# A graph network with an attention block: destination numbers in one transfer, and b3 loaded and added later

## The diff under test

The destination numbers of the last sixteen chunks came in four transfers: fifteen whole chunks, and three pieces that fill up the last one. Now numpy lays them out as sixteen rows, ahead of the launch, and one transfer brings them. The load of b3 (256 numbers, repeated on 128 partitions) moves from batch 1 to batch 21, behind the load of the third layer's weights. GpSimd's addition of b3 leaves the loop of the layernorm and gets one of its own behind it. VectorE's residual addition waits for its own triple of x plus b3 and no longer for all of them.

```diff
--- before.py
+++ after.py
@@ -109,7 +109,7 @@
         step(t, t % unroll, t // unroll)
 
 
-def build(nc, x, dst, edges, first_w, later_w, third_w, b3, w_fx, b_fx, w_x, b_x, w_slice, b_slice,
+def build(nc, x, dst, dst_last, edges, first_w, later_w, third_w, b3, w_fx, b_fx, w_x, b_x, w_slice, b_slice,
           w_q, w_k, w_v, w_out, b_out, temperature, out):
     N, F = x.shape
     E = edges.shape[0]
@@ -435,15 +435,7 @@
             def rest_of_dst():
                 sp.dma_start(dst_two[0:FOURS - TWOS, :], dst[TWOS * CHUNK_EDGES:E_LAST].rearrange(
                     "(c e) -> c e", e=CHUNK_EDGES)).then_inc(dst_in, 16)
-                sp.dma_start(dst_few[0:FEW - 1, 0:LAST_EDGES], dst[E_LAST:E_TAIL].rearrange(
-                    "(c e) -> c e", e=LAST_EDGES)).then_inc(dst_in, 16)
-
-                row = dst.rearrange("(a e) -> a e", a=1)
-                tail = E - E_TAIL
-                ends = TAIL_GROUPS * LAST_GROUP
-                sp.dma_start(dst_few[FEW - 1:FEW, 0:tail], row[:, E_TAIL:E]).then_inc(dst_in, 16)
-                sp.dma_start(dst_few[FEW - 1:FEW, tail:ends], row[:, E - (ends - tail):E]).then_inc(dst_in, 16)
-                sp.dma_start(dst_few[FEW - 1:FEW, ends:LAST_EDGES], row[:, E - (LAST_EDGES - ends):E]).then_inc(dst_in, 16)
+                sp.dma_start(dst_few[0:FEW, 0:LAST_EDGES], dst_last).then_inc(dst_in, 16)
 
             def tail_chunk(s, done):
                 whole = E_TAIL + TAIL_WHOLE * LAST_GROUP
@@ -471,7 +463,6 @@
                     for a, n in LAST_PARTS:
                         sp.dma_start(x_sb[a:a + n, TILES - 1, :], x[(TILES - 1) * P + a:(TILES - 1) * P + a + n, :]
                                      ).then_inc(x_tail_in, 16)
-                    sp.dma_start(b3_bc, b3.rearrange("(a n) -> a n", a=1).broadcast_to([P, F])).then_inc(b3_in, 16)
                 if what == "x" and before(b, TRIPLES):
                     if past(b, 1):
                         sp.wait_ge(x_in, b * 16)
@@ -482,6 +473,8 @@
                     sp.dma_start(first_sb[:, 0:KF * F], third_w).then_inc(w3_in, 16)
                 if isinstance(b, int) and b == 3:
                     sp.dma_start(later_sb, later_w).then_inc(later_in, 16)
+                if isinstance(b, int) and b == 2 * X_TRIPS + 1:
+                    sp.dma_start(b3_bc, b3.rearrange("(a n) -> a n", a=1).broadcast_to([P, F])).then_inc(b3_in, 16)
 
             run_batches(sp, batch)
 
@@ -618,17 +611,17 @@
 
 
             def add_b3(i, n):
-                pool.wait_ge(xn1_ready, i * X_TILES + n)
                 pool.tensor_tensor(tiles_of(i * X_TILES, n), tiles_of(i * X_TILES, n),
                                    b3_bc.unsqueeze(1).broadcast_to([P, n, F]), ALU.add).then_inc(xb3_ready, 1)
 
             ln_triple(0, X_TILES)
-            pool.wait_ge(b3_in, 16)
             with pool.Fori(1, TRIPLES) as i:
                 ln_triple(i, X_TILES)
-                add_b3(i - 1, X_TILES)
             ln_triple(TRIPLES, 1)
-            add_b3(TRIPLES - 1, X_TILES)
+            pool.wait_ge(b3_in, 16)
+            pool.wait_ge(xn1_ready, TILES)
+            with pool.Fori(0, TRIPLES) as i:
+                add_b3(i, X_TILES)
             add_b3(TRIPLES, 1)
 
             pool.wait_ge(win_psum, CHUNKS)
@@ -930,7 +923,7 @@
             dve.wait_ge(lowest_ready, 2 * len(L1_RUNS) + 1)
             dve.tensor_reduce(lowest[:, :], steps_of, AX.X, ALU.add).then_inc(h1e_added, 1)
             dve.wait_ge(h1e_added, 1)
-            dve.wait_ge(dst_in, 16 * 5)
+            dve.wait_ge(dst_in, 16 * 2)
             relative(FOURS - TWOS, base_two, dst_two, rel_two, 0)
             relative(FEW, base_few, dst_few[:, 0:LAST_EDGES], rel_few, 1)
             dve.wait_ge(agg_clear, 3)
@@ -993,6 +986,7 @@
 
             def residual(step, i, n, bank):
 
+                dve.wait_ge(xb3_ready, i + 1)
                 dve.wait_ge(l3_psum, step + 1)
                 add_l3(i, n, bank).then_inc(x2_ready, 1)
 
@@ -1022,7 +1016,6 @@
                     dve.wait_ge(h1x_ready, 2 * (TRIPLES + 1))
                     add_h1e(L1_AT[b], bank_of(b))
                 if isinstance(b, int) and b in L3_AT:
-                    dve.wait_ge(xb3_ready, TRIPLES + 1)
                     residual(L3_AT[b], L3_AT[b], X_TILES, bank_of(b))
                 if h == 0:
                     n_regs = UNROLL * groups
@@ -1664,10 +1657,14 @@
     edges = np.asarray(inputs['edge_attr_256'])
     two, four = TWOS * P * SUBTILES, FOURS * P * SUBTILES
     last = four + (TRIPS * UNROLL - 1 - FOURS) * LAST_P * SUBTILES
+    dst = np.asarray(inputs['dst'])
+    rows = LAST_P * SUBTILES
+    ends = -(-(len(dst) - last) // (LAST_P * ROWS_PER_PART)) * LAST_P * ROWS_PER_PART
+    few = np.concatenate([dst[four:], dst[len(dst) - (ends - (len(dst) - last)):], dst[len(dst) - (rows - ends):]])
     w1, w2 = np.asarray(inputs['L0_gnn_W1']), inputs['L0_gnn_W2']
     half = w1.shape[0] // 2
     laid = {
-        'x': inputs['x'], 'dst': inputs['dst'],
+        'x': inputs['x'], 'dst': dst, 'dst_last': few.reshape(-1, rows),
         'edges': np.concatenate([chunk_rows(edges[:two], 2, P), chunk_rows(edges[two:four], CHUNK_GROUPS, P),
                                  chunk_rows(edges[four:last], CHUNK_GROUPS, LAST_P), edges[last:]]),
         'first_w': np.concatenate([by_partition(w1[:half]), by_partition(inputs['L0_gnn_b1']),
```

## The computation

```python
x = x + gnn(layernorm(x), edge_attr, dst)      # x: 6250 x 256, edges: 100000 x 256, float32, dst sorted
x = x + ffn(layernorm(x))                      # attention over 64 slices, 8 heads

def gnn(v, edge_features, dst):
    aggr = segment_sum(edge_features, dst, num_segments=6250)
    h = relu(concat([v, aggr], -1) @ W1 + b1)
    h = relu(h @ W2 + b2)
    return h @ W3 + b3
```

## The kernel as it stood

| what | value |
|---|---|
| time, median of 3 runs | 614.66 us (613.57 to 614.98) |
| profiled execution: its own time | 614.99 us |
| profiled execution: span | 613.2 us |
| TensorE (matmul) busy | 585.9 us, 96% |
| VectorE busy | 375.6 us, 61% |
| ScalarE busy | 349.9 us, 57% |
| GpSimd busy | 227.6 us, 37% |
| chain that ended last | TensorE 77%, DMA 15% |

### Profiler output for the unedited kernel

How to read it: one execution, slowest core, us unless ns; L and a number is a source line. 1 busy time by engine, 2 the same in 40 slices (tenths; PEclk the granted TensorE clock), 3 DMA queues, 4 the chain that set the end, 5 groups by cost and what they waited for, 6 DMA issues and landing times.

```text
span 613.2 us, 11235 instructions
## 1 busy us (share of the span) xinstructions
PE 585.9 (96%) x3335; PEld 343.3 (56%) x3335; DVE 375.6 (61%) x1044; ACT 349.9 (57%) x498; POOL 227.6 (37%) x291
## 2 busy tenths in 40 slices
PE   5789999989999999999999999999999998999998
PEld 2455555645655555454668543433343434888886
DVE  6845545435667656646466898988888886322222
ACT  5245656623121221322225799989999975777773
POOL 4345565600000000000034566776666663695000
PEclk7699999999999999999999999999999999999999
DMA  8999999999999999999212467646556553011112
GB/s 325 402 414 402 420 417 419 399 401 371 383 355 368 392 366 375 372 383 352 78 46 55 70 115 112 113 93 120 110 110 115 111 113 68 27 77 77 77 77 84
DMA packets 101853, 140.47 MB, mean 229 GB/s; under 512 B 82763, under 2 KB 83745, under 8 KB 89141
## 3 DMA queue, kind: packets, MB, share of 16 engines
q1 hardware_dynamic: 101669, 139.72, 67.7%
q10 hardware_dynamic: 144, 0.26, 0.2%
HBM read 114.29 MB, written 6.40 MB: 197 GB/s over the span
## 4 chain that ended last, share of the span: by engine, by line
PE 77%; DMA 15%; DVE 2%; issue 1%; SPq 1%; ACT 1%; POOL 1%; ACTq 0%; DVEq 0%; POOLq 0%
DMA ring_mem<-edges_in 14%; PE ps L1636 14%; PE ps L1294 13%; PE ps L1540 12%; PE ps L1549 11%; PE ps L1414 7%; PE ps L1329 7%; PE ps L1335 7%; PE ps L1324 2%; PE ps L1406 1%; SPq L429 1%; DMA big<-side 1%; ACT ring_mem L790 1%; DVE ring_mem L1170 0%; DVE ring_mem L1172 0%
## 5 line engine op out<-in xcount | busy, mean ns | idle before, releaser
L1041 DVE TENSOR_TENSOR big<-big,ps 128x64 f32 x319 | 70.7, 222 | 96.8 <-PE ps L1324 49.7
L1294 PE MATMUL ps<-ring_mem,side 128*32 128x256 f32 (+1 forms) x1596 | 102.5, 395 | 15.6 <-DMA ring_mem<-edges_in 15.6
L1540 PE MATMUL ps<-side,ring_mem 128*128 128x512 f32 x196 | 93.7, 600 | 2.4 <-ACT ring_mem L790 2.4
L1294 PEld LDWEIGHTS ps<-ring_mem,side 128*32 128x32 f32 (+1 forms) x1596 | 51.1, 112 | 51.0 <-issue 26.2
L1636 PE MATMUL ps<-side,ring_mem 128*128 128x256 f32 x360 | 77.9, 379 | 0.0
L1636 PEld LDWEIGHTS ps<-side,ring_mem 128*128 128x128 f32 x360 | 68.4, 190 | 9.3
L735 ACT ACTIVATE side<-ps 128x512 f32<-128x512 f32 (+1 forms) x50 | 25.5, 511 | 81.2 <-PE ps L1294 81.2
L674 POOL TENSOR_TENSOR ring_mem<-ring_mem 128x512 f32<-128x512 f32 x48 | 61.2, 1275 | 28.8 <-DVE ring_mem L1184 28.8
L872 ACT ACTIVATE ring_mem<-big 128x1024 uint16 (+1 forms) x45 | 60.6, 1356 | 15.7 <-PE ps L1636 15.7
L635 POOL MEMSET ring_mem<- 128x128 f32 x1 | 0.2, 205 | 176.7 <-PE ps L1294 176.7
L1540 PEld LDWEIGHTS ps<-side,ring_mem 128*128 128x128 f32 x196 | 34.1, 189 | 53.3 <-issue 27.2
(11 more groups left out here) (144 smaller groups left out, 832.2 us busy)
## 6 DMA issues: line engine op xcount, KB each, us to landing
ring_mem<-edges_in SPq DMA_DIRECT2D x99, 1024.0 KB, 7.9
x_sb<-x_in SPq DMA_DIRECT2D x16, 384.0 KB, 5.7
result<-x_sb SPq DMA_DIRECT2D x16, 384.0 KB
ring_mem<-ring_mem SPq DMA_TRANSPOSE x49, 2.4
big<-side SPq DMA_TRANSPOSE x49, 3.1
side<-later_w_in SPq DMA_DIRECT2D x1, 512.0 KB, 7.6
ring_mem<-edges_in SPq DMA_DIRECT2D x2, 256.0 KB, 5.0
ring_mem<-L_ffn_W_x_in SPq DMA_DIRECT2D x2, 256.0 KB, 3.0
```

The costliest lines, as they stand in the source:

```text
L1041: dve.tensor_tensor(win, win, found[:, :, q * WINDOW:(q + 1) * WINDOW], ALU.add).then_inc(groups_added, 1)
L1294: return mm(ps[q * WINDOW:(q + 1) * WINDOW, SUM_BANKS[h], col:col + F], lhsT=hot[0:parts, h * 2 + j, t, :], rhs=ring8[0:parts, h * 2 + j, ...
L1540: last = mm(ps[:, s % 2, :], lhsT=xn_t[:, s % 2, k, :], rhs=wc[:, k, :], start=(k == 0), stop=(k == KF - 1))
```

## Timing with the edit

Run time went up by 1.2%.

The changed kernel takes 620.72 us (median of 4 runs, 619.71 to 623.40) against 614.12 us for the kernel before (four runs here, one more than in the table above): 6.6 us more, a ratio of 1.0115 with a 95% interval of 1.0087 to 1.0142. The forecast was 613.8 us and at most 615.2 us.

What follows compares the result with a forecast made beforehand. The prediction took transfers of edge chunks to bound the kernel until about 133 us and TensorE's matmuls after. Savings of 0.45 us (b3) and 0.4 us (three small transfers), together 0.85 us, gave 613.8 us, range 612.6 to 615.2.

Steps and rivals of the forecast that it cites:

- The moved parts should cost nothing: GpSimd's sixteen additions (29 us) and the b3 load queued near 130 us: both ready before the residual at 154.5 us, cost nothing.
- The strongest way to end slower: After 130 us: late b3 delays next batch's edges, GpSimd's additions slow VectorE's one-hot work until TensorE waits; 615.9 us.
- both terms: Edges delayed by b3 near 130 us, and VectorE's one-hot work slowed by GpSimd's additions; together 615.9 us.
- The gain of 0.85 us at the start: Early transfers: 0.45 us from moving b3's load, 0.4 us from three fewer small transfers, passing to the end unchanged.
- the window from 15 to 17 us: Transfers at the tail of x: b3's load shares this window, 355 GB/s against 422 before; moving it wins 0.45 us.
- b3 late in the queue delays the edges: Transfer queue near 130 us: b3 delays the next batch's edge chunks; part of the slower case of 615.9 us.
- TensorE sets the pace after 133 us, without a gap: From about 133 us the chain is matmuls without a gap, so the 0.85 us should reach the end unchanged.

## Review

### Why the prediction was wrong

**The main cause: back-to-back additions on GpSimd, put where VectorE had no time to spare.** In their own loop behind the later load of b3, the additions ran without a pause from 140.8 to 171.7 us, and VectorE's comparisons for the one-hot matrices, both of whose operands are in SBUF, took 1654 ns each in place of 416. VectorE fell behind; the addition that takes up the first layer's matmuls of batch 26 came 3.1 us after TensorE had done them. TensorE waited 3.22 us for it and then ran eight matmuls in 5.37 us in place of 3.63. This is 3.22 + 1.74 = 4.96 us of the 6.6 us lost. Holding the loop back to 140 us with b3 loaded early, so with that one thing late, gave 621.57 us against 614.04 before; spreading the same additions over the batches, with b3 still loaded late, gave 614.33 us against 614.80.

The Trainium skill, "SBUF — State Buffer", sections "Who interferes with whom" and "Summary: rules for kernel authors", states that a VectorE instruction with two SBUF inputs contends with a GpSimd instruction that reads SBUF, not with one that only writes it, and that the later one waits for the other's end. The traces agree on each point: 1654 ns beside additions, at most 426 ns beside forty memsets that, put in the additions' place, kept GpSimd about as busy, and, with or without GpSimd, 221 ns for additions of sums with one operand in PSUM and 414 ns for statistics with their one operand in SBUF. The waiting can be read from single instructions of the changed kernel: beside an addition that ran 1.82 us from 154.01 us, a comparison that began at 154.62 us took 1.49 us, so it ended 0.28 us after the addition did. The longest comparison took 2.05 us, which is no more than one addition (1.84 us) and a comparison of its own (0.42 us).

Point by point:

- *"The moved parts should cost nothing": wrong, and the step that failed.* I had looked at whether GpSimd had time (it had) and whether x plus b3 would be ready (it was). What the additions do to VectorE's instructions beside them I had put at nothing in the sum, and I had not looked at VectorE's own time. Before, each addition lay between two rounds of the layernorm, while the transfers set the pace. With b3 loaded early and the additions back to back from 123 to 153 us the comparisons took 1.64 us as well, and the kernel 614.28 us: the lag was absorbed, but for 0.30 us. From 154 us on, residual additions (0.95 us) and statistics (1.5 us a triple) come on top, VectorE has no gap left, and the lag is still there when batch 26 does a first-layer step whose result the second layer needs in the very next batch. That the place decides is shown by the times; that it does so through these instructions is read from the timelines and was not tried by itself.
- *The strongest way to end slower, that late edges and slowed one-hot work make TensorE wait, 615.9 us: right in its second half, too small.* The slowed comparisons and the waiting TensorE are what happened. Late edges were not needed: with b3 loaded early and only the loop late, the loss was all there (621.57 us). I gave both terms together about 1.2 us, and the wait with the slower matmuls behind it cost 4.96 us. The slowing itself could have been read before: the slowest comparison in the trace of before took 1176 ns against a median of 418, and two of them that began at 28.38 us, beside an addition that ran 1.81 us from 27.46 us, took 1.51 us in place of about 0.74.
- *The gain of 0.85 us at the start: wrong.* I had handed slow windows to the transfers that lay near them. b3 itself, issued at 6.20 us, landed only 12.4 us later, behind the window from 15 to 17 us that I had given it. With b3 and three small transfers gone, the window from 7 to 9 us moved 233 GB/s (253 before), and those from 15 to 19 us 377 and 390 (355 and 396 before). With only the destination numbers in one transfer and the wait per triple, the kernel took 614.33 us against 614.80, ratio 0.9999 (0.9972 to 1.0026). What was taken out is not what mainly makes those windows slow; what does stays open.
- *b3 late in the queue delays the edges: not shown as a loss of time.* From the end of batch 20's sums to the third layer of batch 23 took 17.80 us before and 17.79 us with load and additions back at their old place; with the late load it took 18.65 us in the changed kernel, 19.34 with the additions spread, 19.39 without them and 18.39 with memsets in their place. But with the load early and the additions held back to 140 us it took 19.26 us, so the load can't be told from what else moves the edges there. The times of the three kernels with the late load and no back-to-back additions show 0.4 to 2.0 us more than before (ratios 1.0006, 1.0009 and 1.0032, the first two with intervals that hold 1).
- *TensorE sets the pace after 133 us, without a gap: right for the kernel before, not for the changed one.* There the chain still holds the landing of an edge chunk, 11.53 us from 140.44 us, and then the standstill. Behind it the matmuls do set the pace, which is why nothing of the loss was given back: the chain is 6.5 us late at 186 us (186.15 against 179.63) and 6.6 us at 532 us (532.40 against 525.82).

Of the 6.5 us between the two profiles, 4.96 are the standstill and the slower matmuls behind it, 0.85 are the longer way from batch 20 to batch 23, and 0.7 are there at 134 us already. Batch 20's sums ended anywhere from 131.05 to 134.44 us in the eight profiles, in no order that the differences between the kernels explain, so I give neither the 0.85 nor the 0.7 a cause.

### What to carry to other kernels

An engine with time to spare is not free to use: before work is moved to it, ask which memory operands the engines beside it have then, and read what one of their instructions takes beside such work already. VectorE's comparisons with two operands in SBUF took 1654 ns beside GpSimd additions that read SBUF; its additions with an operand in PSUM, or the comparisons beside memsets, were not slowed. So the place for such GpSimd work is beside VectorE's PSUM additions, as the additions spread one to a batch showed (no comparison over 427 ns). And a slowed engine cost next to nothing here (a gap of 0.30 us with the loop from 123 us) until its lag met a step that another engine needed at once (3.22 us with it from 140.8 us).

### What the runs showed of the hardware that was not expected

The standstill was followed by a slower clock. Windows of the kernel before, then of the changed one (us, busy us by engine, clock, DMA share, GB/s):

```profile
178.00:183.00 5.00, 5.00 (x52) 3.92 (x48) 2.76 (x11) 1.23 (x3) 0.00 (x0) 1.00 0.94 347
```

```profile
178.00:183.00 5.00, 4.52 (x7) 1.99 (x8) 3.25 (x15) 0.87 (x2) 0.00 (x0) 0.66 0.71 292
```

A mean granted clock of 0.66 lies between the two levels, 1.2 and 2.4 GHz: TensorE ran at the lower one for a part of the window. Ahead of it TensorE had done nothing for 3.22 us, and for 4.00 us with b3 loaded early and the loop of additions held back to 140 us, where the same eight matmuls took 5.37 us too. The fall makes the wait dearer by 1.74 us.

The load of b3, 128 KB from one row of 1 KB, goes with a loss of transfer time that its bytes don't explain. Two windows of the kernel without the additions while the load was under way (issued at 129.8 us, landed 10.2 us later):

```profile
134.00:136.00 2.00, 2.00 (x6) 0.84 (x5) 0.69 (x1) 0.00 (x0) 0.00 (x0) 1.00 0.88 356
136.00:138.00 2.00, 1.92 (x25) 0.93 (x27) 0.69 (x1) 1.00 (x1) 0.00 (x0) 1.00 0.45 178
```

In all four kernels with the late load a window of 2 us near 136 us has a share of 0.45 to 0.63 and 178 to 242 GB/s; in the four with the load early no window from 130 to 142 us falls below 0.95. At about 420 GB/s, 128 KB would be 0.3 us; the missing half of 2 us is about 1 us. The reason was not looked for.
